# Graph network and transformer layer on one core: four load and store buffers in the three projection stages, and TensorE turning the next block's halves between this block's projections

## The diff under test

Both stages get four load buffers, four store buffers and two copied tiles for each half. A load now waits for the turning of the block four before it, a bias addition for the store of the block four before it. TensorE's order becomes: turn the first half of block n+1, project the first half of block n, turn the second half of block n+1, project the second half of block n. ScalarE's copy waits, besides, for the projection two blocks earlier that read the same copied tile. Loops run over four blocks instead of two. The arithmetic is unchanged. Core of the diff (`update_nodes` gets the same as `start_sums`, with its own names):

```diff
-        x_in = [sb(f"x_in{b}", [P, BLOCK]) for b in range(2)]
-        turned = [sb(f"turned{h}", [P, HALF]) for h in range(2)]
-        new_sums = [sb(f"new_sums{b}", [P, BLOCK]) for b in range(2)]
+        x_in = [sb(f"x_in{q}", [P, BLOCK]) for q in range(4)]
+        turned = [[sb(f"turned{b}{h}", [P, HALF]) for h in range(2)] for b in range(2)]
+        new_sums = [sb(f"new_sums{q}", [P, BLOCK]) for q in range(4)]
...
         @block.sync
-            def load(n, i, b, last, kept):
-                sp.wait_ge(x_turned[b][1], i)
-                gate(g, sp)
...
+            def load(n, q, kept, after):
+                if after:
+                    sp.wait_ge(x_turned[1], n - 3)
+                    gate(g, sp)
+                sp.dma_start(block_of(g, kept, n, x_in[q]), rows_of(g.x, n * BLOCK)).then_inc(x_loaded[q], 16)
...
         @block.tensor
-            def body(n, i, b, last, kept):
-                x_rows = block_of(g, kept, n, x_in[b])
-                pe.wait_ge(x_loaded[b], i * 16 + 16 * (len(pieces) if last else 1))
-                for h in range(2):
-                    pe.wait_ge(x_copied[h], n)
...                 # turn half h
-                for h in range(2):
-                    pe.wait_ge(x_copied[h], n + 1)
-                    pe.wait_ge(bias_added[h], n)
...                 # project half h
+            def turn(n, i, q, h, kept, last=False):
+                x_rows = block_of(g, kept, n, x_in[q])
+                if h == 0:
+                    pe.wait_ge(x_loaded[q], i * 16 + 16 * (len(pieces) if last else 1))
+                pe.wait_ge(x_copied[h], n)
+                for r in range(4):
+                    at = (4 * h + r) * D
+                    mm = pe.transpose(ps_turn[h][:, r * P:(r + 1) * P], x_rows[:, at:at + D], g.ident[:, :])
+                mm.then_inc(x_turned[h], 1)
+
+            def project(n, q, h):
+                pe.wait_ge(x_copied[h], n + 1)
+                pe.wait_ge(bias_added[h], n)
+                for r in range(4):
+                    mm = pe.matmul(ps_sum[h][:, r * D:(r + 1) * D], turned[q % 2][h][:, r * P:(r + 1) * P],
+                                   g.Wna_sb[:, :], start=True, stop=True)
+                mm.then_inc(projected[h], 1)
+
+            def step(n, i, q, kept, last=False):
                 for h in range(2):
+                    turn(n + 1, i + (q == 3), (q + 1) % 4, h, kept, last)
+                    project(n, q, h)
...
         @block.scalar
+            def body(n, i, q, after):
                 for h in range(2):
-                    act.wait_ge(x_turned[b][h], i + 1)
-                    act.copy(turned[h][:, :], ps_turn[h][:, :]).then_inc(x_copied[h], 1)
+                    act.wait_ge(x_turned[h], n + 1)
+                    if after > 1:
+                        act.wait_ge(projected[h], n - 1)
+                    act.copy(turned[q % 2][h][:, :], ps_turn[h][:, :]).then_inc(x_copied[h], 1)
...
         @block.vector
-                    dve.wait_ge(sums_stored[b], i * 16)
+                    dve.wait_ge(sums_stored[q], i * 16)
...
+def over_fours(g, eng, body):
+    for later, i in enumerate(loop(eng, 0, g.BLOCKS // 4)):
+        for q in range(4):
+            body(i * 4 + q, i, q, later * 4 + q)
+    body(g.BLOCKS - 1, g.BLOCKS // 4, 0, 8)
```

More of the change, by code:

```diff
@@ L555, in start_sums @@
         ps_sum = [ctx.enter_context(nc.psum_tensor(f"ps_sum_a{h}", [P, 512], F32)) for h in range(2)]
-        x_loaded = [sem(f"x_loaded{b}") for b in range(2)]
-        x_turned = [[sem(f"x_turned{b}{h}") for h in range(2)] for b in range(2)]
+        x_loaded = [sem(f"x_loaded{q}") for q in range(4)]
+        x_turned = [sem(f"x_turned{h}") for h in range(2)]
         x_copied = [sem(f"x_copied{h}") for h in range(2)]
@@ L561, in start_sums @@
         bias_added = [sem(f"bias_added{h}") for h in range(2)]
-        sums_stored = [sem(f"sums_stored{b}") for b in range(2)]
+        sums_stored = [sem(f"sums_stored{q}") for q in range(4)]
         earlier_ready = sem("earlier_ready")
@@ L565, in start_sums @@
         pieces = parts_of(g.TAIL_PARTS)
+        assert g.EARLY % 4 == 0
         block = ctx.enter_context(nc.Block(no_gpsimd_drain=True))
@@ L581, in _ @@
-            over_early_blocks(g, sp, load)
+            def load(n, q, kept, after):
[3 more added lines that the diff above has]
+                sp.dma_start(block_of(g, kept, n, x_in[q]), rows_of(g.x, n * BLOCK)).then_inc(x_loaded[q], 16)
+            for first, end, kept in ((0, g.EARLY // 4, KEPT), (g.EARLY // 4, g.BLOCKS // 4, NOT_KEPT)):
+                for later, i in enumerate(loop(sp, first, end)):
+                    for q in range(4):
+                        load(i * 4 + q, q, kept, later or not kept)
@@ L583, in _ @@
+            sp.wait_ge(x_turned[1], g.BLOCKS - 4)
+            gate(g, sp)
+            for a, z in pieces:
+                sp.dma_start(x_in[0][a:z, :], rows_of(g.x, (g.BLOCKS - 1) * BLOCK + a * ROWS, (z - a) * ROWS)
+                             ).then_inc(x_loaded[0], 16)
         @block.tensor
         def _(pe):
-            def body(n, i, b, last, kept):
-                x_rows = block_of(g, kept, n, x_in[b])
-                pe.wait_ge(x_loaded[b], i * 16 + 16 * (len(pieces) if last else 1))
-                for h in range(2):
-                    pe.wait_ge(x_copied[h], n)
[L591 to L594, removed]
-                for h in range(2):
-                    pe.wait_ge(x_copied[h], n + 1)
-                    pe.wait_ge(bias_added[h], n)
[L599 to L602, removed]
@@ L604, in _ @@
-            over_early_blocks(g, pe, body, fixed=True)
+            def turn(n, i, q, h, kept, last=False):
[7 more added lines that the diff above has]
+                mm.then_inc(x_turned[h], 1)
@@ new lines, in _ @@
+            for h in range(2):
+                turn(0, 0, 0, h, KEPT)
+            for n in range(g.EARLY):
+                step(n, n // 4, n % 4, KEPT if n < g.EARLY - 1 else NOT_KEPT)
+            for i in loop(pe, g.EARLY // 4, g.BLOCKS // 4 - 1):
+                for q in range(4):
+                    step(i * 4 + q, i, q, NOT_KEPT)
+            for n in range(g.BLOCKS - 5, g.BLOCKS - 1):
+                step(n, n // 4, n % 4, NOT_KEPT, n == g.BLOCKS - 2)
+            for h in range(2):
+                project(g.BLOCKS - 1, 0, h)
@@ L606, in _ @@
         @block.scalar
         def _(act):
-            def body(i, b):
-                n = i * 2 + b
+            def body(n, i, q, after):
                 for h in range(2):
-                    act.wait_ge(x_turned[b][h], i + 1)
-                    act.copy(turned[h][:, :], ps_turn[h][:, :]).then_inc(x_copied[h], 1)
[L614 to L617, removed]
+                    act.wait_ge(x_turned[h], n + 1)
+                    if after > 1:
+                        act.wait_ge(projected[h], n - 1)
+                    act.copy(turned[q % 2][h][:, :], ps_turn[h][:, :]).then_inc(x_copied[h], 1)
@@ L619, in _, with body @@
+            over_fours(g, act, body)
         @block.vector
         def _(dve):
-            def body(i, b):
-                n = i * 2 + b
+            def body(n, i, q, after):
                 for h in range(2):
                     dve.wait_ge(projected[h], n + 1)
-                    dve.wait_ge(sums_stored[b], i * 16)
+                    dve.wait_ge(sums_stored[q], i * 16)
                     dve.tensor_tensor(
-                        new_sums[b][:, h * HALF:(h + 1) * HALF].rearrange("p (r c) -> p r c", c=D),
+                        new_sums[q][:, h * HALF:(h + 1) * HALF].rearrange("p (r c) -> p r c", c=D),
@@ L629, in body @@
                         ps_sum[h][:, :].rearrange("p (r c) -> p r c", c=D),
                         g.bn_all[:, :].unsqueeze(1).broadcast_to([P, 4, D]), ALU.add).then_inc(bias_added[h], 1)
[L632 to L635, removed]
+            over_fours(g, dve, body)
             dve.wait_ge(earlier_ready, 3)
@@ L649, in _, with store @@
                       channel_multiplier=1).then_inc(earlier_ready, 1)
-            def store(i, b):
-                n = i * 2 + b
+            def store(n, i, q, after):
                 for h in range(2):
@@ L655, in store @@
                 gate(g, pool)
[L656 to L663, removed]
+                pool.dma_start(rows_of(g.sums[0], n * BLOCK), new_sums[q][:, :]).then_inc(sums_stored[q], 16)
+            over_fours(g, pool, store)
+            for q in range(4):
+                pool.wait_ge(sums_stored[q], 16 * ((g.BLOCKS + 3 - q) // 4))
     nc.clear_and_free_semaphores(sems)
     nc.all_engine_barrier()
+def over_fours(g, eng, body):
+    for later, i in enumerate(loop(eng, 0, g.BLOCKS // 4)):
+        for q in range(4):
+            body(i * 4 + q, i, q, later * 4 + q)
+    body(g.BLOCKS - 1, g.BLOCKS // 4, 0, 8)
 def update_nodes(g, s, k):
@@ L671, in update_nodes @@
     n0 = k * g.BLOCKS
-    slot0 = [k * ((g.BLOCKS + 1 - b) // 2) for b in range(2)]
```

(77 more changed lines are left out.)

## The computation

```python
# x: (50000, 128); three message-passing steps, then a transformer layer on the same graph
for _ in range(3):                                     # L0
    e = relu(concat([h[src], h[dst]]) @ Wm1 + bm1) @ Wm2 + bm2      # 25000 edges
    m = segment_sum(e, dst, num_segments=50000)
    h = relu(concat([h, m]) @ Wn + bn)                 # = relu(h @ Wn[:128] + m @ Wn[128:] + bn)
x = layernorm(x + h)
x = layernorm(x + L1(x, ...))      # edge attention, batch norm, feed-forward, batch norm
```

## The kernel as it stood

| | before |
|---|---|
| median of 3 runs | 4893.36 us (4891.3 to 4899.8) |
| profiled execution, its own time / its span | 4894.78 us / 4892.7 us |
| TensorE matmul busy | 4195.9 us (86%) |
| TensorE weight load busy | 3300.4 us (67%) |
| VectorE / ScalarE / GpSimd busy | 3017.2 / 1461.3 / 2651.1 us |
| moved by DMA | 1023.57 MB, mean 209 GB/s |
| stores issued in `start_sums` (49) | 30.1 to 190.5 us of the span |
| stores issued in the first `update_nodes` (49) | 1025.8 to 1184.6 us |
| stores issued in the second `update_nodes` (49) | 2013.8 to 2174.5 us |
| VectorE idle until a store has landed | 88.1 us in `start_sums`, 181.6 us in both `update_nodes` |
| store of a block, issue to landing, median | 4.6 us |

### One profiled run, no edit

How to read it: one execution, slowest core, us unless ns; L and a number is a source line. 1 busy time by engine, 2 the same in 40 slices (tenths; PEclk the granted TensorE clock), 3 DMA queues, 4 the chain that set the end, 5 groups by cost and what they waited for, 6 DMA issues and landing times. The chain is left out here.

```text
span 4892.7 us, 113795 instructions
## 1 busy us (share of the span) xinstructions
PE 4195.9 (86%) x26286; PEld 3300.4 (67%) x26286; DVE 3017.2 (62%) x8045; ACT 1461.3 (30%) x3054; POOL 2651.1 (54%) x2995
## 2 busy tenths in 40 slices
PE   7799999987999999879999994049999997589953
PEld 6677777776777777767777773048888886544433
DVE  4366666643666666436666666866666666856588
ACT  2211111122111111221111114754444443333367
POOL 1376777713777767127777662148888885000034
PEclk9999999999999999999999997579999999989955
DMA  7788787877777777786777776879999997720358
GB/s 261 242 242 240 240 241 240 241 264 254 208 206 207 206 206 207 237 272 203 206 206 206 206 206 194 287 213 189 188 183 188 182 188 157 245 95 0 116 207 290
DMA packets 826420, 1023.57 MB, mean 209 GB/s; under 512 B 117191, under 2 KB 696838, under 8 KB 826342
## 3 DMA queue, kind: packets, MB, share of 16 engines
q1 hardware_dynamic: 474470, 512.91, 34.5%
q0 software_dynamic: 165040, 336.74, 27.5%
q10 hardware_dynamic: 186832, 173.00, 10.5%
HBM read 654.02 MB, written 368.18 MB: 209 GB/s over the span
## 5 line engine op out<-in xcount | busy, mean ns | idle before, releaser
L768 POOL DMA_INDIRECT gathered_m<-sums,numbers_m x1176 | 1117.2, 950 | 466.5 <-issue 366.5
L1203 ACT ACTIVATE hidden_m<-ps_hidden_m,bm_col 128x512 f32<-128x512 f32 x294 | 202.0, 687 | 1793.8 <-PE ps_hidden_m L1087 1793.8
L768 POOL DMA_INDIRECT gathered_m<-in_x_dram,numbers_m x588 | 559.0, 951 | 239.7 <-issue 189.1
L1097 PE MATMUL ps_msg_m<-Wm2n_sb,hidden_m 128*128 128x128 f32 x4704 | 573.4, 275 | 0.2 <-issue 0.2
L1083 PE MATMUL ps_hidden_m<-turned_m,Wm_sb 128*128 128x512 f32 x1176 | 556.9, 596 | 0.0
L1087 PE MATMUL ps_hidden_m<-turned_m,Wm_sb 128*128 128x512 f32 x1176 | 552.6, 592 | 0.0
L1097 PEld LDWEIGHTS ps_msg_m<-Wm2n_sb,hidden_m 128*128 128x128 f32 x4704 | 548.9, 192 | 0.4 <-issue 0.4
L1159 PE MATMUL ps_sum_m<-messages_m,spread_m 128*128 128x128 f32 x4410 | 540.8, 275 | 2.4 <-DVE messages_m L1287 2.4
L1297 DVE TENSOR_TENSOR window_sums_m<-ps_sum_m,bands_m 128x256 f32<-128x256 f32 (+1 forms) x882 | 405.8, 488 | 192.0 <-PE ps_sum_m L1159 174.7
L1159 PEld LDWEIGHTS ps_sum_m<-messages_m,spread_m 128*128 128x128 f32 x4410 | 515.8, 192 | 4.4 <-DVE messages_m L1287 2.9
L768 POOL DMA_INDIRECT gathered_t<-x_table,numbers_t x392 | 390.0, 995 | 129.7 <-issue 113.9
(11 more groups left out here) (189 smaller groups left out, 7425.8 us busy)
## 6 DMA issues: line engine op xcount, KB each, us to landing
bands_m<-sums SPq DMA_DIRECT2D x441, 128.0 KB
bands_m<-sums SPq DMA_DIRECT2D x294, 192.0 KB
sums<-window_sums_m ACTq DMA_DIRECT2D x294, 192.0 KB
sums<-window_sums_m ACTq DMA_DIRECT2D x441, 128.0 KB, 2.4
sums_in_u<-sums SPq DMA_DIRECT2D x98, 512.0 KB
sums<-new_sums_u POOLq DMA_DIRECT2D x98, 512.0 KB, 4.6
near_offsets_m<-near_table SPq DMA_DIRECT2D x294, 128.0 KB
bands_m<-sums SPq DMA_DIRECT2D x441, 64.0 KB
```

What stands on the lines that cost most here:

```text
L768: pool.indirect_dma_start(out=into, out_offset=None, in_=table, in_offset=bass.IndirectOffsetOnAxis(ap=index, axis=0)).then_inc(s["gathere ...
L1097: mm = pe.matmul(ps_msg[:, j * D:(j + 1) * D], hidden[m][:, j * P:(j + 1) * P], g.Wm2n_sb[:, m, :], start=(m == 0), stop=(m == 1))
L1203: act.activation(hidden[0][:, :], ps_hidden[0][:, :], ACT.Relu, bias=g.bm1_col[:, 0:1]).then_inc(s["hidden_ready"][0], 1)
```

## Timing with the edit

Faster: a run takes 1.8% less time than it did.

The changed kernel takes 4806.01 us (median of 5 runs, 4801.52 to 4812.36) for 4893.36 us before: ratio 0.9824, 95% interval 0.9811 to 0.9836. That is 87 us faster, more than twice the 37 us forecast, and outside the range of the prediction (4844 to 4877 us).

The account below looks back on a forecast made before the run. DMA was taken to bound the dense stages at 3.0 us a block. Savings of 16 us in the first and 24 us in the other two, less some 2 us for the longer fill, gave 4856 us, range 4844 to 4877.

Parts of the forecast that it names:

- the two waits that the change takes away: Dense stages: TensorE's 0.25 us wait for ScalarE's copy, and VectorE's wait for a landed store, which now and then reaches TensorE.
- Two limits side by side: Dense stages: TensorE's cycle of 3.17 us a block and the store buffers sit close together; the change takes away both.
- TensorE's own cycle: Dense stages: 1.88 us from projections to next turns plus 1.29 us to next projections, 3.17 us a block, copy wait included.
- the store buffers: Dense stages: VectorE waits for a landed store in every block; four buffers give a store two blocks more.
- The DMA ceiling: Dense stages: DMA engines, 0.89 to 0.90 busy, top out at about 355 GB/s, 2.95 us a block, 3.0 us with gaps.
- TensorE's floor: Dense stages: without both waits TensorE needs at least 1.88 + 8 x 0.12 = 2.8 us a block.
- The longer fill: Dense stages: the first projection stands behind turns of the second block, costing some 2 us of the saving.
- Nothing elsewhere: Outside the three dense stages: no other stage changes.
- The way to the other side: Dense stages: four loads crowd the stores, 320 or 305 GB/s, 3.4 us a block, kernel 4905 us; chance of slower 0.03.

## Review

### Why the prediction was too small

The prediction said: faster, 4856 us, range 4844 to 4877. Measured were 4806.01 us for 4893.36. The direction was right, and so were the two waits that the change takes away. The limit that was to hold the changed kernel was wrong: the prediction named DMA at 3.0 us a block, and it is TensorE at 2.65 us.

**The main cause of the gain.** TensorE streams without a gap in the three dense stages. Before, a block of 24 records took 3.31 to 3.35 us there (a stage's length over its 48 steps); it now takes 2.65 us, 24 records of 0.110 us, with matmul and weight load busy for 40.00 of 40 us. The stages together went from 479.9 to 380.9 us. With each product replaced by a transpose, which cuts TensorE's records from 24 to 16 a block, the block fell further, to 2.48 us (one run, 4779.9 us), so TensorE was what the changed kernel's block waited for.

**Two limits side by side, right.** The prediction named TensorE's own cycle (3.17 us) and the store buffers, and said that the change takes away both. Apart they are worth little: with all the buffers and the old order the kernel took 4884.3 us, for 4899.8 us before on the same chip, and with the new order and only two store buffers 4909.4 us, no gain at all. With the new order and only two load buffers it took 4917.8 us. Order, load buffers and store buffers together give 87 us. The second copied tile for each half, also part of the change, was not taken back by itself. The copy wait is 0.25 us a block on the matmul row, but turning a block and then projecting it costs 3.18 - 2.65 = 0.53 us a block over streaming: the weight-load row stood idle for 0.49 us at the same place.

**The DMA ceiling, wrong, and the step that failed.** The prediction held that the DMA engines come first. It divided the rate by their busy share, 316 to 320 GB/s by 0.89 to 0.90, called 355 GB/s the top, and so put a block at 2.95 and then 3.0 us. The changed kernel moves 394 GB/s, and with less work on TensorE 406 to 418 GB/s. The share isn't a fraction of a capacity: it adds up the time of packets, which grows when more are under way. With four buffers and the old order it read 0.98 at 332 GB/s, for 0.90 at 320 before, which by the same division is a ceiling of 339 GB/s; in the changed kernel it read 1.02 at 394 GB/s. The Trainium skill warns of this in Perfetto Trace Analysis, Identifying the Most-Contended Engine, where occupancy of the 16 DMA engines is called misleading and the rate is to be used. These traces agree: the share was near 1 at 332, 394 and 418 GB/s. The same page (Roofline) gives about 435 GB/s as the ceiling of one core alone; the most that a stretch of 40 us shows here is 418 GB/s, just under it.

The trace of the kernel before held a sign of it. These are its rates from 1060 to 1140 us in 40 slices of 2 us each:

```profile
GB/s 324 281 356 250 367 233 383 330 338 332 350 291 324 330 338 367 279 336 238 397 338 317 344 348 311 303 346 301 363 268 344 358 293 307 274 291 320 307 356 256
```

Eight of them are above 355 GB/s, the highest is 397. So short a slice proves no lasting rate, but it speaks against a top at 355.

What it cost: 3.0 - 2.65 = 0.35 us a block over 147 blocks is 51 us. That this is just the miss (4856 - 4806 = 50 us) is luck, as two other errors cancel. The stages together got 99 us shorter where 40 were forecast, 59 us apart and not 51: the two `update_nodes` stages had been 158.8 / 48 = 3.31 and 160.7 / 48 = 3.35 us a block long, and the stretch that the prediction read them from gave 3.24. Against that, 10.5 us came back outside the stages for 2 set aside.

**TensorE's floor, too high.** The prediction put at least 2.8 us, from 16 records in 1.88 us and 8 at 0.12 us. Measured were 2.65 us, 0.11 us a record. The 1.88 us of the matmul row held a start-up after the wait. The weight-load row of the same block of the kernel before has the 16 projecting records start 1.78 us ahead of the next turning ones, 0.11 us a record:

```profile
1101.10 1.86 PEld L723 LDWEIGHTS ps_sum_u<-Wna_sb,turned_u 128*128 128x128 f32 x16 [0.49 <-ACT turned_u L705]
...
1102.88 0.91 PEld L717 LDWEIGHTS ps_turn_u<-ident,sums_in_u 128*128 128x128 f32 x8
```

Even with a correct DMA ceiling the forecast would have been 2.8 us a block and some 29 us short of 4856, 4827 us, still 21 us too high.

**The longer fill, smaller than set aside.** About 2 us were set aside, since the first projection stands behind turns of the second block. In the first `update_nodes` it is 7.60 us from the first turning record to the first store, for 6.95 us before. Four loads at once don't delay the first one: from its issue to that record it is 3.4 us, for 3.5 us before. Between the first stage and the second 2.7 us came back all the same, because the first load was issued 6.8 us after TensorE's last record of the message stage, for 4.1 us before; in the four experiments that was 4.6 to 6.5 us. Why it varies is open. Between the second stage and the third nothing came back (829.2 and 829.3 us).

**Nothing elsewhere, not quite, and open.** Behind the third stage the span is 7.4 us longer, in code that the change doesn't touch. The message stage there is as long as before (its last product comes 813.7 us after the last dense store before, and 813.8 us now); the difference arises behind it. In the profiles of all four experiments that part was 2727 to 2730 us, in the one profile of the kernel before 2718 us. The medians point the same way: with the old order and all the buffers the stages are 19.8 us shorter and the kernel 15.5 us, with two store buffers the stages are 0.4 us longer than in the profile before and the kernel 9.6 us. Spread between runs (4888 to 4907 us for the kernel before) may be part of it, a side effect of the change outside its stages another; neither was shown.

**The way to the other side, not seen.** The prediction feared that four loads in flight would crowd the stores. In the changed kernel a store lands in 3.7 us (median of the two `update_nodes` stages) for 4.6 us before. Longer landings did show with all the buffers and the old order: a store took 6.4 us there (median), while the rate rose only from at most 320 GB/s to 327 to 332 GB/s. The kernel still gained its 16 us, as TensorE's own cycle held the loop.

### What to carry to other kernels

A busy share of DMA isn't a fraction of what DMA can do. To say whether DMA will cap a faster kernel, look for the highest rate in any stretch with the same kind of packets, and if none is higher, widen the range to the side of "not capped": here the cap read from the share was 355 GB/s and the rate reached 394. And read the time of a block over a whole stage, not over a good stretch of it: 3.24 us from 80 us of trace stood for 3.31 and 3.35.

Where two cycles lie within a few per cent of each other, price the whole change by the limit that is left when both are gone, and each part by the cycle that it leaves standing. Deeper buffers without the new order gave 16 us, the new order with two store buffers or two load buffers made the kernel slower, all together gave 87 us. And reordering an in-order engine moves the moments at which buffers come free: recount each buffer's slack in the new order.

Take an engine's floor from its records at full stream, on the weight-load row as well as on the matmul row; a wait of 0.25 us on the matmul row stood for 0.53 us of lost streaming.

### What the runs showed of the hardware

- One core's DMA moved 394 GB/s of half loads, half stores (128 partitions, 512 KB each) in the changed kernel and 406 to 418 GB/s with less TensorE work, each over 40 to 60 us. The Trainium skill, DMA: Bandwidth & Descriptors, Specifications, gives about 358 GB/s as the limit of memory for a core and 435 GB/s as that of the path to on-chip memory; these runs, on one core alone, pass the first and stay under the second.
- In a full stream a 128x128 fp32 record on TensorE takes 0.110 us whether it turns or projects; a turn is one record and a product two, so a product costs twice a turn.
- The granted clock answers to gaps within these stages: with two store buffers it read 0.84 and 0.82 in the 10 us from 125 to 135 us, the first half of which had only 2.60 of 5 us of matmuls; in the changed kernel it was 1.00 in every stretch shown.
